# Another order of the calls in a slot on all five queues, and of a step of the first attention

## The diff under test

The layer norm takes the tokens in two halves, with two loads; the squares are summed on ScalarE (one activation for each of eight tiles, with its sum as second output) in place of a multiply and a reduction on VectorE, and the first half of the transposed tokens is copied by ScalarE. In a step of the first attention the four scores are issued in two pairs and the value products in two halves behind them; the maxima of the next group are dealt to the steps by a table; the last group's scores rotate over three PSUM tiles. In the layers every queue gets another order. Some calls move one slot on, with `former_...` units: `values`, `take_out`, `normalise`, `denominators`, the cosine product `rotate(u, 0)`, `spread`, two of three `pregate` calls, `scale_by_deviation`, the low split of the tokens. `soften`, `take_qk`, `project_qk`, `inverse_deviation`, `gates` and `split_tokens` are each cut into their parts, which are called apart; `score` moves from before `project_qk` to behind it. One slot is added at the end (`LAST_SLOT + 1`). The instructions in the layers stay the same.

```diff
@@ -226,7 +229,7 @@
         GUARD = MAXIMA * KC
-        guard_before = lambda kt: GUARD * min(kt, KT - 2) // (KT - 2)
+        guard_before = lambda kt: (0, 9, 14, 19, 24, 29, 34, 34, 34)[kt]
@@ -240,10 +243,18 @@
         gbank = lambda n: pG[:, (n % 2) * BANK:(n % 2 + 1) * BANK]
+        LAST_GROUP = (NG - 1) * KT * GROUP
+        def score_tile(n):
+            return (pS0, pS1)[n % 2] if n < LAST_GROUP else (pS0, pS1, pG)[(n - LAST_GROUP) % 3]
         first_tile = lambda t: (pG, pS1, pacc, pS0)[t % GROUP]
         def sync(sp, load_next):
-            sp.dma_start(xtok[:, :, :], x.rearrange("(t p) d -> p t d", p=P)).then_inc(x_in, 16)
+            tokens = x.rearrange("(t p) d -> p t d", p=P)
+            for part in range(2):
+                sp.dma_start(xtok[:, half_of(part), :], tokens[:, half_of(part), :]).then_inc(x_in[part], 16)
             sp.dma_start(misc[:, :], cA_misc).then_inc(const_in, 16)
@@ -322,19 +333,26 @@
         def vector(dve):
-            bc = lambda t: t[:, :].rearrange("p (t o) -> p t o", o=1).broadcast_to([P, KT, D])
-            dve.wait_ge(x_in, 16)
-            nc.vector.tensor_reduce(total[:, :], xtok[:, :, :], axis=AX.X, op=ALU.add).then_inc(ln, 1)
-            dve.wait_ge(mean_scaled, 1)
-            nc.vector.tensor_tensor(xc[:, :, :], xtok[:, :, :], bc(mean), ALU.subtract).then_inc(ln, 1)
-            dve.wait_ge(ln, 2)
-            nc.vector.tensor_tensor(sq[:, :, :], xc[:, :, :], xc[:, :, :], ALU.mult).then_inc(ln, 1)
-            dve.wait_ge(ln, 3)
-            nc.vector.tensor_reduce(var[:, :], sq[:, :, :], axis=AX.X, op=ALU.add).then_inc(ln, 1)
+            bc = lambda t, part: t[:, half_of(part)].rearrange("p (t o) -> p t o", o=1).broadcast_to([P, KT // 2, D])
+            def token_sums(part):
+                dve.wait_ge(x_in[part], 16)
+                nc.vector.tensor_reduce(total[:, half_of(part)], xtok[:, half_of(part), :], axis=AX.X, op=ALU.add).then_inc(summed, 1)
+            def centre_tokens(part):
+                dve.wait_ge(mean_scaled, part + 1)
+                nc.vector.tensor_tensor(xc[:, half_of(part), :], xtok[:, half_of(part), :], bc(mean, part), ALU.add).then_inc(centred, 1)
+            token_sums(0)
+            token_sums(1)
+            centre_tokens(0)
+            centre_tokens(1)
+            dve.wait_ge(centred, 2)
             dve.wait_ge(rstd_done, 1)
-            nc.vector.tensor_tensor(sq[:, :, :], xc[:, :, :], bc(rstd), ALU.mult).then_inc(xn_ready, 1)
-            dve.wait_ge(transposed, 1)
-            nc.vector.tensor_copy(xnt[:, :], pG[:, :]).then_inc(xnt_ready, 1)
+            for part in range(2):
+                nc.vector.tensor_tensor(sq[:, half_of(part), :], xc[:, half_of(part), :], bc(rstd, part), ALU.mult).then_inc(xn_ready, 1)
+            dve.wait_ge(transposed, 2)
+            nc.vector.tensor_copy(xnt[:, S // 2:S], pG[:, S // 2:S]).then_inc(xnt_ready, 1)
@@ -375,13 +393,21 @@
-            act.wait_ge(ln, 1)
-            nc.scalar.activation(mean[:, :], total[:, :], ACT.Copy, scale=1.0 / D).then_inc(mean_scaled, 1)
             act.wait_ge(eps_set, 1)
-            act.wait_ge(ln, 4)
+            for part in range(2):
+                act.wait_ge(summed, part + 1)
+                nc.scalar.activation(mean[:, half_of(part)], total[:, half_of(part)], ACT.Copy, scale=-1.0 / D).then_inc(mean_scaled, 1)
+                act.wait_ge(mean_scaled, part + 1)
+                for t in range(half_of(part).start, half_of(part).stop):
+                    ins = nc.scalar.activation(dev[:, t, :], xtok[:, t, :], ACT.Square, bias=mean[:, t:t + 1], accum_out=var[:, t:t + 1])
+            ins.then_inc(squared_tokens, 1)
+            act.wait_ge(squared_tokens, 1)
             nc.scalar.activation(lnvar[:, :], var[:, :], ACT.Ln, scale=1.0 / D, bias=epsc[:, 0:1]).then_inc(lnvar_done, 1)
             act.wait_ge(lnvar_done, 1)
             nc.scalar.activation(rstd[:, :], lnvar[:, :], ACT.Exp, scale=-0.5).then_inc(rstd_done, 1)
+            act.wait_ge(transposed, 1)
+            nc.scalar.activation(xnt[:, 0:S // 2], pG[:, 0:S // 2], ACT.Copy).then_inc(xnt_first, 1)
             def take_first_values():
@@ -413,7 +439,7 @@
                             act.wait_ge(valued, g * KT + kt - 1)
-                        nc.scalar.activation(prob[:, n % NPROB, :].rearrange("p (c n) -> p c n", c=C), chunks((pS0, pS1)[n % 2]),
+                        nc.scalar.activation(prob[:, n % NPROB, :].rearrange("p (c n) -> p c n", c=C), chunks(score_tile(n)),
                                              ACT.Exp, scale=SCALE_A).then_inc(exped, 1)
@@ -422,15 +448,18 @@
             pe.wait_ge(const_in, 16)
-            pe.wait_ge(xn_ready, 1)
-            for t in range(KT):
-                last = nc.tensor.transpose(pG[:, t * P:(t + 1) * P], sq[:, t, :], ident)
-            last.then_inc(transposed, 1)
+            for part in range(2):
+                pe.wait_ge(xn_ready, part + 1)
+                for t in range(half_of(part).start, half_of(part).stop):
+                    last = nc.tensor.transpose(pG[:, t * P:(t + 1) * P], sq[:, t, :], ident)
+                last.then_inc(transposed, 1)
             pe.wait_ge(w_in, 16)
-            pe.wait_ge(xnt_ready, 1)
+            pe.wait_ge(xnt_first, 1)
             for n, dst in enumerate((pS0, pS1, pacc, pG)):
                 for c in range(2):
                     cols = CHA if n < 2 else BANK
+                    if n == 0 and c == 1:
+                        pe.wait_ge(xnt_ready, 1)
                     nc.tensor.matmul(dst[:, c * BANK:c * BANK + cols], w[:, n * D:(n + 1) * D],
@@ -454,10 +483,13 @@
                     pe.wait_ge(m_in, NDMA_SHIFT * (g + 1))
-                if n >= 2:
+                in_last = n - LAST_GROUP
+                if in_last < 2 and n >= 2:
                     pe.wait_ge(exped, n - 1)
+                elif in_last > 2:
+                    pe.wait_ge(exped, n - 2)
                 h = head(g, hd)
-                dst = (pS0, pS1)[n % 2]
+                dst = score_tile(n)
                 for c in range(C):
@@ -476,15 +508,16 @@
-            def values(g, kt):
-
-                pe.wait_ge(exped, (g * KT + kt + 1) * GROUP)
-                if kt == 0 and g:
-                    pe.wait_ge(acc_taken, g)
+            def values(g, kt, half):
                 some = pieces(kt)
-                begun = set()
-                for n, (a, b, c, which, from_diag) in enumerate(some):
-                    first, begun = c not in begun, begun | {c}
+                middle = len(some) // 2
+                if half == 0:
+                    pe.wait_ge(exped, (g * KT + kt + 1) * GROUP)
+                    if kt == 0 and g:
+                        pe.wait_ge(acc_taken, g)
+                for n, (a, b, c, which, from_diag) in enumerate(some[0:middle] if half == 0 else some[middle:]):
+                    first = c not in [x[2] for x in some[0:n + half * middle]]
                     if from_diag:
@@ -495,7 +528,8 @@
                                                 stationary, moving, start=(kt == 0 and first), stop=False, skip_group_check=True)
-                last.then_inc(valued, 1)
+                if half == 1:
+                    last.then_inc(valued, 1)
@@ -531,16 +565,30 @@
                     maxima = range(guard_before(kt), guard_before(kt + 1)) if g + 1 < NG else range(0)
-                    for at in range(2 * GROUP):
-                        for i in maxima[len(maxima) * at // (2 * GROUP):len(maxima) * (at + 1) // (2 * GROUP)]:
+                    def eighths(lo, hi):
+                        for i in maxima[len(maxima) * lo // 8:len(maxima) * hi // 8]:
                             g_step("max", g + 1, i)
-                        if at % 2 == 0:
-                            score(g, kt, at // 2)
-                        elif at == 3 and kt + g >= 1:
-                            values(g - (kt == 0), (kt - 1) % KT)
-                        elif at == 5 and kt == KT - 2 and g + 1 < NG:
-                            g_step("turn", g + 1, 0)
-            values(NG - 1, KT - 1)
+                    before = (g - (kt == 0), (kt - 1) % KT) if g or kt else None
+                    eighths(0, 3)
+                    score(g, kt, 0)
+                    score(g, kt, 1)
+                    eighths(3, 5)
+                    if before:
+                        values(*before, 0)
+                    eighths(5, 6)
+                    if kt == KT - 2 and g + 1 < NG:
+                        g_step("turn", g + 1, 0)
+                    eighths(6, 7)
+                    score(g, kt, 2)
+                    score(g, kt, 3)
+                    eighths(7, 8)
+                    if before:
+                        values(*before, 1)
+            values(NG - 1, KT - 1, 0)
+            values(NG - 1, KT - 1, 1)
@@ -769,20 +817,22 @@
-            for s in range(NU):
-                swap(s)
-                spread(s)
-                invert_denominators(s)
+            for s in range(NU + 1):
```

(251 more changed lines are left out.)

## The computation

```python
xn = layernorm(x)                              # x: 4 x 1024 x 128
# first attention: 16 heads of 8, rotary positions; softmax over all keys, then the causal mask
coefs = where(causal, softmax(q @ k.T / sqrt(8)), 0);  a = (coefs @ v) @ w_o.T
# six layers on t = xn: local attention (16 heads of 64, window 32), then a gated feed-forward
for i in range(6):
    q, k, v = split(shift_tokens(t) @ Wqkv[i])
    q, k = rotary(l2norm(q) * q_scale[i]), rotary(l2norm(k) * k_scale[i])
    t = local_softmax_attention(8 * q, k, v) @ Wo[i] + t
    h, gate = split((layernorm(shift_tokens(t)) * g[i] + b[i]) @ W1[i] + b1[i])
    t = (h * gelu(gate)) @ W2[i] + b2[i] + t
out = x + a + t
```

## Where the time went without the edit

| | us |
|---|---|
| median of 3 runs (lowest, highest) | 869.39 (868.75, 872.99) |
| the profiled execution, its own time | 872.05 |
| its span on the slowest core | 870.5 |
| spans of the 8 cores | 863.0 to 870.5 |
| PE busy (share of the span) | 727.5 (84%) |
| DVE busy | 572.7 (66%) |
| ACT busy | 562.3 (65%) |
| POOL busy | 375.6 (43%) |
| mean granted TensorE clock of the cores | 0.949 to 0.967 |

### Its profile

The page is one execution under the profiler, slowest core; times in us unless marked ns, Lnnn a source line. Parts: engine busy times, 40 slices in busy tenths (PEclk is TensorE's granted clock), DMA queues, the critical chain, the costliest instruction groups (busy, mean ns, idle before and its releaser), DMA issues.

```text
span 870.5 us, 30488 instructions; the slowest of 8 cores (863.0 to 870.5 us)
## 1 busy us (share of the span) xinstructions
PE 727.5 (84%) x10528; PEld 459.4 (53%) x10528; DVE 572.7 (66%) x974; ACT 562.3 (65%) x1131; POOL 375.6 (43%) x333
## 2 busy tenths in 40 slices
PE   2968888777799899989989889888888888788884
PEld 1524333334566565655656556555665566455662
DVE  3657566604778776787767677668766668576752
ACT  0305555676667788677777677777767677576732
POOL 9503113253545454464544445445543445444420
PEclk9759999999999999999999899999999989899986
DMA  3138000014656465564545545466444644435410
GB/s 97 57 69 212 25 2 2 2 38 137 186 154 172 127 162 161 149 184 119 154 132 155 158 126 152 130 168 166 122 140 117 179 132 118 121 92 160 134 41 14
DMA packets 90637, 103.64 MB, mean 119 GB/s; under 512 B 10868, under 2 KB 80500, under 8 KB 90228
## 3 DMA queue, kind: packets, MB, share of 16 engines
q1 hardware_dynamic: 90488, 101.69, 42.4%
HBM read 24.06 MB, written 1.55 MB: 29 GB/s over the span
## 4 chain that ended last, share of the span: by engine, by line
PE 35%; DVE 17%; issue 15%; DMA 11%; ACT 10%; SPq 6%; POOL 5%; DVEq 1%; ACTq 0%; POOLq 0%
DMA swp<-raw 7%; PE pqk L1195 4%; PE a_pacc L496 4%; POOL rot L832 3%; PE pscore L1225 3%; DVE a_halfmax L361 3%; DVE swp L911 3%; DMA rinv<-rinvc 3%; PE a_pS L462 2%; PE pqk L1204 2%; PE a_pG L445 2%; DVE qkn L922 2%; PE pattn L1253 2%; PE pqk L1272 2%; ACT sq L1066 2%
## 5 line engine op out<-in xcount | busy, mean ns | idle before, releaser
L832 POOL TENSOR_TENSOR rot<-rot,swp 128x640 f32<-128x640 f32 (+5 forms) x96 | 145.0, 1510 | 138.9 <-DVE swp L911 136.8
L836 POOL TENSOR_TENSOR prob<-prob,rec 128x320 f32<-128x320 f32 (+2 forms) x96 | 114.0, 1188 | 204.2 <-DVE rec L940 204.2
L922 DVE SCALAR_TENSOR_TENSOR qkn<-rinv,rot 128x640 f32<-128x640 f32 (+5 forms) x96 | 89.9, 937 | 72.7 <-POOL rot L832 45.0
L911 DVE TENSOR_TENSOR swp<-swp,table 128x640 f32<-128x640 f32 (+5 forms) x96 | 94.8, 988 | 53.3 <-DMA swp<-raw 53.2
L416 ACT ACTIVATE a_work<-a_pS 128x544 f32<-128x544 f32 x128 | 76.0, 623 | 77.5 <-PE a_pS L462 76.6
L911 DVE TENSOR_TENSOR rot<-raw,table 128x640 f32<-128x640 f32 (+5 forms) x96 | 78.3, 815 | 31.5 <-ACT raw L1067 30.8
L1204 PE MATMUL pqk<-sq,consts 128*64 128x320 f32 (+5 forms) x384 | 72.7, 452 | 22.7 <-ACT sq L1066 21.1
L1062 ACT ACTIVATE raw<-pqk,scales 128x320 f32<-128x320 f32 (+5 forms) x96 | 49.9, 520 | 61.7 <-PE pqk L1195 61.5
L361 DVE TENSOR_REDUCE a_halfmax<-a_pG 128x1 f32<-128x512 f32 x102 | 66.2, 686 | 35.3 <-PE a_pG L445 34.0
L1253 PEld LDWEIGHTS pattn<-probt,va 64*64 64x64 f32 x1856 | 59.5, 134 | 42.4 <-issue 42.4
L318 POOL TENSOR_TENSOR a_diag<-a_work,a_misc 128x128 f32<-128x128 f32 (+1 forms) x80 | 33.2, 417 | 111.7 <-ACT a_work L416 110.3
(11 more groups left out here) (155 smaller groups left out, 1590.2 us busy)
## 6 DMA issues: line engine op xcount, KB each, us to landing
swp<-raw SPq DMA_DIRECT2D x112, 160.0 KB, 2.5
rinv<-rinvc SPq DMA_DIRECT2D x112, 160.0 KB, 2.9
vb<-va SPq DMA_DIRECT2D x52, 192.0 KB, 3.2
raw_w<-in_w_qk SPq DMA_DIRECT2D x48, 128.0 KB, 2.6
vb<-va SPq DMA_DIRECT2D x32, 128.0 KB, 2.9
raw_w<-in_w_v SPq DMA_DIRECT2D x24, 128.0 KB, 2.7
wo<-in_w_oB SPq DMA_DIRECT2D x24, 128.0 KB, 2.8
swp<-raw SPq DMA_DIRECT2D x16, 192.0 KB, 2.2
```

Of the source, the lines that this page charges most:

```text
L832: nc.gpsimd.tensor_tensor(rot[:, u % 2, :, 0:n], rot[:, u % 2, :, 0:n], swp[:, u % 2, :, 0:n], ALU.add).then_inc(rotated, 1)
L836: nc.gpsimd.tensor_tensor(prob_view(u), prob_view(u), by_column(rec, u), ALU.mult).then_inc(prob_ready, 1)
L911: nc.vector.tensor_tensor(dst[:, u % 2, :, 0:n], src[:, u % 2, :, 0:n], table[:, which:4:2, lo:hi], ALU.mult).then_inc(done, 1)
L922: nc.vector.scalar_tensor_tensor(qkn[:, q:k + 1:k - q, lo:hi], rinv[:, u % 2, :, 0:n], 1e12, rot[:, u % 2, :, 0:n], ALU.min, ALU.mult).the ...
```

## Expected

The prediction took PE as the layers' busiest engine, with its idle time, about 70 us, as what can be gained. Its terms, 24 + 2 + 5 - 3 = 28 us off, gave 841 us, 8 times in 10 between 816 and 866.

## Timing with the edit

Faster: a run takes 4.2% less time than it did.

| | before | after |
|---|---|---|
| median (lowest to highest), us | 871.19 (868.75 to 873.97) | 835.18 (833.43 to 840.3) |
| the profiled execution, its own time | 872.05 | 833.43 |
| its span on the slowest core | 870.5 | 831.9 |
| end of the first attention in it | 198.7 | 184.5 |
| what follows, the layers | 671.8 | 647.4 |

The change made the kernel faster: ratio 0.9579, 95% interval 0.9532 to 0.9626, 36 us by the medians. The ratio leaves out the one run of the changed kernel in which four of the eight cores ran at a lower clock than the others (840.3 us). The spans differ by 38.6 us, of which 14.2 lie in the layer norm and first attention and 24.4 in the layers. In the trace before, the first attention ends at 198.7 us, and not near 205.

A forecast was written before the change was run, and what follows sets the result against it.

The forecast's parts named there:

- Layers, predicted 24 us: In the layers, two fifths of 61 us of PE's waits are kept as gain: 24 us.
- a tail of 3: At the end of the layers, the added slot costs up to 3 us.
- four waits of PE: Layers, per 300 us: score for keys 9.3, sum_squares for squares 9.2, turn for probabilities 5.3, feed-forward's mean for stream 3.9.
- two sources: In the layers, score stands behind both projections and its input is made a slot earlier, giving the long round slack.
- The fear of the chunk borders: Layers: PE waits about 3 us at each of 12 chunk borders, ending at 875 us; slower by over 0.5%: 0.10.
- First attention, predicted 5 us: Third score tile and split value products bring 3 us in the last group, 2 us in the groups before.
- Layer norm, predicted 2 us: DVE loses a multiply and a reduction of 1.23 and 1.22 us for eight overlapping ACT squares: 2 us.

## Review

### Why the prediction was nearly right, and where it missed

The main cause of the 36 us (871.19 to 835.18 us, ratio 0.9579) is the layers' new order, about 25 us, with the first attention second, about 12 us. In the layers TensorE (PE) had stood idle for 92 us, because VectorE, on which PE's next products depend, stood waiting for work that another engine had only just been given. The new order asks for these results later, and PE's idle time is 67 us. The parts of the layers and of the first attention were told apart on the chip: with the layer norm and first attention alone the kernel took 859.81 us, ratio 0.986 (0.9839 to 0.9881), and its layers were as long as before (673.4 us, where they took 671.8).

- **Layers, predicted 24 us less a tail of 3: right in size, in part by luck.** The prediction added up four waits of PE and took two fifths of them as kept; no row gave this share. The four waits fell by 47 us and others rose by 28, and with smaller changes 25 us were kept. Units 0 to 95 took 627.2 us before and 602.3 after, 25 us less. PE's busy time was 580 us in both, its idle time fell from 92 to 67 us. The tail with the added slot grew by 0.5 us and not by 3, since the chain behind the last unit is the same (44.5 and 45.0 us).
- **Why the layers gain, predicted from PE's waits: half right.** The prediction took two sources: score's place behind the projections, and its input, the normalised keys, made a slot earlier. The second is the wrong way round. VectorE normalised unit s-1 in slot s before and unit s-2 after, so the keys come a slot later, in the very slot in which TensorE scores them; PE's wait for them still fell from 29.3 to 13.6 us. The first doesn't bring the gain by itself: with score alone moved behind the projections that wait fell to 1.9 us, but TensorE's wait for the divided probabilities rose from 10.0 to 28.1, and the kernel took 882.48 us, 1% slower than before. What counts is the slack in the round, the chain of calls across the queues that a unit takes, up to the point where it holds up the next one. VectorE works in order too, and had been standing for 98.2 us in front of the swapped copy and GpSimd's sum, whose results the changed kernel asks for later, behind other work or a whole slot on; 10.0 us are left. Where that latency was cut by other means (the swap's copy taken out of the round), the old order gained 18 us (ratio 0.9792) and the new one at most 4 to 5 (0.9524 against 0.9579). So the round was on the path before, and the new order has nearly taken it off. Of those 18 us in the old order, PE's idle time gave 9.6; the other 8.4 came with a granted clock of 0.98 in place of 0.96.
- **No part of the layers' order that was tried brings the gain alone.** VectorE's new order with the other queues in the old one: 1014.36 us, ratio 1.1605. The changed kernel with VectorE's normalise put back one slot: 1004.12 us. With its denominators put back: 989.7 us. In the last two a round between queues is closed within a single slot: with normalise put back it took 7.8 us in a slot that takes 6.0 in the changed kernel. For VectorE's order alone the round was not followed. The queues' orders are one schedule, and the gain belongs to the set. Which of the moves of TensorE, ScalarE, GpSimd and the DMA queue are needed was not tried, except for score.
- **The fear of the chunk borders: the wait came, at a third of its price.** The prediction's way to a slower kernel had PE wait 3 us at each of 12 borders for the split tokens. It waited 11.8 us in 10 cases, 1.2 us each. The feed-forward's first product waits another 18.8 us for its input, which was 2.8 before. These two are 30 of the 67 us that PE is still idle in the layers; another 16 lie in the last 45 us, behind the last unit's start.
- **First attention, predicted 5 us: the term that was mis-sized.** From the first group's outputs to the last it took 97.3 us before and 84.4 after, 12.9 less, with 4.7 in the last group and 3.1 and 5.1 in the two before it. PE's idle time there fell from 20.3 to 8.5 us. The prediction gave 3 us to the last group and 2 to those before, but the groups before had the same 6 to 7 us of idle time each. It read the last group from the stretch of 170 to 210 us, of which the last 11.3 belong to the layers. Two of PE's waits fell most. In the last group it no longer waits for ScalarE's exponentials (4.4 us before), as the third score tile would have it. In the two groups before it, the wait for VectorE's maxima was halved; the first line is before, the second after:

```profile
PE a_pG L445 <- DVE a_halfmax L361: 7.4, 19, 0.6
```

```profile
PE a_pG L474 <- DVE a_halfmax L379: 3.8, 13, 0.8
```

Which of the parts did it (the pairs of scores, the halves of the value products, the table of maxima, the third score tile of the last group) was not taken apart.
- **Layer norm, predicted 2 us: 5.2 won and 1.3 kept.** The prediction counted only the work taken off VectorE. The transposed tokens were ready at 13.4 us and not at 18.6, but ScalarE's copies of the values wait for GpSimd's memsets, which end at 26.6 us in either kernel.

### What to carry to other kernels

Where several in-order queues walk the same slots, find the rounds: start at a call that waits for another engine, go through what that engine has to finish first, and count how many slots pass until you are back. In the mean a slot can't be shorter than any round's length divided by the slots it spans. A call that is moved on one queue only, while the calls that feed it or use it stand where they were on the others, can close a shorter round: in the three such cases with VectorE's calls the kernel took 990 to 1014 us, where the old order took 871 and the full new one 835. The sign that the round is off the path is in single slots: before, PE was idle in nearly every slot, and after, most plain slots had no idle time of PE at all (6.02 us of 6.02, for example), and of the waits that were left the longest sums were those for the feed-forward's input (18.8 us), for the keys (13.6, of which 5.1 in one slot) and at the chunk borders (11.8).

A wait list of the busiest engine gives a ceiling of the gain (92 us idle before, 25 recovered) but not the call to move: the longest wait on it, 29.3 us in front of score, was nearly removed by moving score alone, and the kernel got slower.

### What the runs showed of the hardware

One long wait of TensorE is followed by the lower of its two clock levels. In the changed kernel it stood for 5.06 us in front of score, behind VectorE, which had waited 6.86 us for the spread norms. The stretch with this wait has a clock of 0.98. In the 7 us behind it TensorE is busy throughout, at 0.50, which is 1.2 GHz and not 2.4:

```profile
702.83 0.37 PE L1308 MATMUL pscore<-mask,identb 128*128 128x256 bf16 x1 [5.06 <-DVE qkn L978]
```

```profile
694.10:702.83 8.73, 3.68 (x57) 3.03 (x56) 1.88 (x4) 5.10 (x11) 0.41 (x1) 0.98 0.70 195
702.83:709.90 7.07, 7.07 (x82) 4.61 (x83) 4.91 (x10) 2.05 (x6) 4.35 (x4) 0.50 0.09 24
```

The granted clock of TensorE fell with the slower orders: the cores' means were 0.832 to 0.862 in the kernel with normalise put back, against 0.941 to 0.953 in the changed one. This stretch of the former has PE busy for 81.58 us in 100, at a mean of 0.75, so for part of it the engine ran at the lower level:

```profile
800.00:900.00 100.00, 81.58 (x1050) 56.10 (x1050) 47.52 (x103) 54.47 (x118) 32.94 (x29) 0.75 0.34 88
```

The Trainium skill ("TensorE: Matmul & The Clock Gate", What's actually happening) says that the chip sets this clock by how busy the array has been; the rows agree in direction. A part of the 169 us is thus the clock's, and how much isn't separated here.
